# Routing sums placed later and local transposes regrouped in a fused attention and routed-block kernel

### Which function is being tuned?

```python
# x: (32, 512, 256); 16 heads of 16
x = _layernorm(x + attn(x))            # dense attention, 512x512 for each head
# second block, 8 heads of 64
light = local_attn(_ln(x), Wqkv, Wout_l)   # windows of 64 that see themselves and both neighbours
s_q, s_kv = x @ rt_q, x @ rt_kv            # routing sums, one number for each row and token
sq, iq = route(x, rt_q, 128); skv, ikv = route(x, rt_kv, 256)
heavy = heavy_attn(x[iq], x[ikv], skv, ...) * sq
x = _layernorm(x + where_selected(iq, heavy, null_q) + light)
```

### What was edited?

Three things are changed. The eight routing sums move from places 11 to 18 to places 17 to 24, and the transpose of their results moves from place 20 to 25. Their elementwise outputs, which nobody reads, go into `vl` instead of into four chunks of `qkl`. The four tiles at steps 1, 3, 5 and 6 of a pair move to steps 1, 2, 3 and 5, and the last two change places: step 3 has T 3 (copied by ScalarE) and step 5 has T 2 (copied by VectorE). The first pair's value projections come in the order 9, 8, 10, 11. The wait for the transposes that free a probability buffer names T 2 instead of T 3 for the odd head, as that is now the last of the two.

```diff
-        names += {5: ["aT 0"], 6: ["aT 1"], 8: ["y 0", "y 1"], 14: ["xl 0"], 15: ["xl 1"], 20: ["rt"], 63: ["O 3"]}.get(at_, [])
+        names += {5: ["aT 0"], 6: ["aT 1"], 8: ["y 0", "y 1"], 14: ["xl 0"], 15: ["xl 1"], 25: ["rt"], 63: ["O 3"]}.get(at_, [])
...
-            if step in (1, 3, 5, 6):
-                n = (1, 3, 5, 6).index(step)
+            if step in (1, 2, 3, 5):
+                n = {1: 0, 2: 1, 3: 3, 5: 2}[step]
                 names.append(f"T {4 * p - 4 + n}" if p else f"lp {(9, 8, 11, 10)[n]}")
...
-            junk = [qkl[:, chunk, E * a:E * (a + 1)] for chunk in (2, 3, 6, 7) for a in range(2)]
+            junk = [vl[:, chunk, E * a:E * (a + 1)] for chunk in range(4) for a in range(2)]
...
-                                    act.wait_ge(c_full, full(f, f"T {4 * ((h - 4) // 2) + 2 * (h % 2) + 1}"))
+                                    act.wait_ge(c_full, full(f, f"T {4 * ((h - 4) // 2) + h % 2 + 1}"))
...
-                                    if "prev" in has and 11 <= 4 * m + k < 11 + 2 * T:
+                                    if "prev" in has and 17 <= 4 * m + k < 17 + 2 * T:
-                                        r, t = divmod(4 * m + k - 11, T)
+                                        r, t = divmod(4 * m + k - 17, T)
```

### What did one profiled run look like?

One profiled execution on the slowest core, in us unless ns is written; L12 is line 12 of the kernel. 1 busy time (PEld: TensorE's weight loads), 2 busy tenths in 40 slices (PEclk: granted clock), 3 DMA queues, 4 the chain that ended last, 5 costly groups with the idle time before them and its releaser, 6 DMA issues. The chain is left out here.

```text
span 4950.7 us, 77232 instructions
## 1 busy us (share of the span) xinstructions
PE 4320.9 (87%) x27192; PEld 2662.4 (54%) x27192; DVE 3104.4 (63%) x6178; ACT 2535.9 (51%) x5404; POOL 1281.8 (26%) x1361
## 2 busy tenths in 40 slices
PE   3799999999999999999999999999998308999998
PEld 1355555555555555555555555555555207888887
DVE  3666666666666666666666666666663365666666
ACT  0455555555555555555555555555555413444443
POOL 1122222222222222222222222222221103444343
PEclk8899999999999999999999999999999759999998
DMA  3222211222111221122211222211200001222121
GB/s 108 74 69 72 65 61 61 65 67 68 62 61 61 66 70 61 61 71 72 65 61 61 64 69 66 64 61 61 63 23 18 6 21 60 75 75 75 61 75 60
DMA packets 192660, 307.37 MB, mean 62 GB/s; under 512 B 40416, under 2 KB 80288, under 8 KB 192288
## 3 DMA queue, kind: packets, MB, share of 16 engines
q1 hardware_dynamic: 192288, 302.48, 19.4%
HBM read 182.52 MB, written 117.70 MB: 61 GB/s over the span
## 5 line engine op out<-in xcount | busy, mean ns | idle before, releaser
L643 DVE TENSOR_REDUCE nmax<-PS 128x2 f32<-128x1024 f32 x1024 | 1252.1, 1223 | 703.1 <-PE PS L895 702.6
L554 ACT ACTIVATE probs<-PS 128x1024 f32<-128x1024 f32 x1024 | 1048.6, 1024 | 563.1 <-PE PS L882 559.8
L510 POOL TENSOR_TENSOR pl_own<-pl_own,recl 128x768 f32<-128x768 f32 x192 | 281.8, 1468 | 1164.1 <-DVE recl L705 1164.1
L882 PE MATMUL PS<-qs,ks 50*128 50x512 f32 x2048 | 516.5, 501 | 28.5 <-ACT probs L554 25.3
L749 PE MATMUL PS<-probs,vx 128*17 128x512 f32 x4096 | 540.3, 599 | 0.0
L895 PE MATMUL PS<-ks,qs 48*128 48x512 f32 x2048 | 441.4, 426 | 66.5 <-DVE nmax L643 47.7
L542 ACT ACTIVATE pl_own<-PS,nml 128x256 f32<-128x256 f32 (+1 forms) x768 | 337.9, 451 | 118.2 <-DVE nml L654 69.4
L882 PEld LDWEIGHTS PS<-qs,ks 50*128 50x128 f32 x2048 | 192.1, 184 | 361.5 <-issue 253.7
L857 PEld LDWEIGHTS PS<-qk,vl 128*64 128x64 f32 x2560 | 186.9, 136 | 192.7 <-ACT qk L594 170.5
L857 PE MATMUL PS<-qk,vl 128*64 128x256 f32 (+3 forms) x2560 | 223.0, 319 | 74.5 <-ACT qk L594 74.1
L196 PE MATMUL PS<-xlT,wl 128*128 128x512 f32 x512 | 226.3, 442 | 68.5 <-DVE xlT L711 68.5
(11 more groups left out here) (231 smaller groups left out, 8958.4 us busy)
## 6 DMA issues: line engine op xcount, KB each, us to landing
parts_d<-parts SPq DMA_DIRECT2D x256, 256.0 KB, 2.0
qs<-parts_d SPq DMA_DIRECT2D x768, 64.0 KB, 2.2
ks<-parts_d SPq DMA_DIRECT2D x768, 64.0 KB, 2.2
xT_s<-in_xT_dram SPq DMA_DIRECT2D x32, 512.0 KB, 3.7
xn<-in_x_dram SPq DMA_DIRECT2D x32, 512.0 KB, 3.8
norm_d<-xn SPq DMA_DIRECT2D x32, 512.0 KB, 2.6
light_d<-x SPq DMA_DIRECT2D x32, 512.0 KB, 3.1
norm<-norm_d SPq DMA_DIRECT2D x32, 512.0 KB, 4.8
```

Source lines behind the costliest of these rows:

```text
L510: nc.gpsimd.tensor_tensor(wide, wide, recl[:, h, 0:3].rearrange("p (j a) -> p j a", a=1) .broadcast_to([P, 3, 2 * P]), ALU.mult).then_inc( ...
L554: nc.scalar.activation(probs[:, 2 * (n % 3):2 * (n % 3) + 2, :], PS[:, 2:4, :], ACT.Exp).then_inc(s_p, 1)
L643: nc.vector.reduce_max(top[:, u // 2 % 4, u % 2, :], PS[:, 0:2, :], AX.X, negate=True).then_inc(s_max, 1)
L882: ins = nc.tensor.matmul(PS[:, 2 + a, :], ks[par][rows, slot, t * P:(t + 1) * P], qs[par][rows, slot, :], start=True, stop=True)
```

### How fast was the old version?

| | |
|---|---|
| time, median of 3 | 4965.06 us (4962.95 to 4969.4) |
| profiled execution: time, span | 4952.39 us, 4950.7 us |
| granted TensorE clock, mean | 0.961 |
| PE busy | 4320.9 us, 87% |
| DVE busy | 3104.4 us, 63% |
| ACT busy | 2535.9 us, 51% |
| POOL busy | 1281.8 us, 26% |
| routing sums and low part of the rows (VectorE) | L731, L711 (64 runs, 1049 ns median) |
| O product (TensorE) | L857 |

### Did it help?

The kernel now needs 0.58% less time.

The changed kernel takes 4937.6 us (median of 5 runs, 4935.05 to 4947.71) where the kernel before takes 4965.06 us (median of 5, 4962.95 to 4975.79): a ratio of 0.9942, 95% interval 0.9927 to 0.9957, or 27 us less. The profiled execution took 4938.74 us, with a span of 4937.0 us and a mean granted clock of 0.958.

The account below looks back on a forecast made before the run. The prediction took TensorE, above 90% busy through the 32 cycles, to bound the kernel where the change acts. Its terms, 22 - 10 + 35 = 47 us and a little for the matmul rate, gave 4910 us, range 4840 to 4975.

Parts of the forecast that it names:

- Sums: Ahead of the last xlT subtraction: moving the 0.82 us sum away saves 0.7 us in each of 31 cycles, 22 us.
- the earlier sums: Before the low part: these sums mostly overlap TensorE's wait for ScalarE's high part, so no saving was credited.
- Transpose of the sums: The routing transpose now follows the last sum closely and may wait 0.3 us, 10 us back.
- Transposes: In the 96 pairs: about 140 us of waits saved against about 105 us of new ones, 35 us net.
- some 0.7 us: Step 2 of a pair: new wait of the transpose until ScalarE's exponentials free its bank.
- 0.4 us more: Step 3 of a pair: estimated extra wait of the transpose for the other head's exponentials.
- the 105 forecast: New waits of the transposes at steps 2 and 3, about 105 us over 96 pairs.
- The other side: Two transposes behind ScalarE's exponentials and copies cost 1.6 us a pair, not 1.1, delaying scores: about 4980 us; slower 0.13.
- the matmul rate: Matmuls after the long low-part wait last 0.60 us instead of about 0.40; recovery not counted on, yet "a little" added.

### Why the prediction had the direction right and twice the size

**The main cause of the measured gain is the move of the routing sums out of VectorE's line ahead of the low part of the transposed rows, for which TensorE waits.** With that half of the change alone the kernel took 4936.3 us where the kernel before took 4963.3, 27 us less; the whole change brought 27 us as well (4937.6 against 4965.1). With the transposes' half alone the ratio was 0.9997 (0.9979 to 1.0014).

- *Sums, forecast 22 us saved from 0.7 us a cycle, because one sum stood ahead of the last subtraction of the low part.* The mechanism was right and the term too small. The interval of place 16, where TensorE waits for the low part, fell from 8.46 to 7.28 us on average, 1.18 us or 37 us over 31 cycles. Of this, 0.87 us is that VectorE ends the subtraction sooner. The sum was not directly ahead of it, as the forecast read the trace (the row maxima, 1.22 us, and a copy, 0.68 us, stand between them), but VectorE doesn't pause there, so the sum's 0.82 us counted in full. That the earlier sums would cost nothing was right for the first of the two subtractions: it starts 1.15 us into place 16 in both kernels. The other 0.31 us, 10 us over 31 cycles, is the lower granted clock behind the wait, which came in 10 of 28 cycles before and in 6 after. With the sums of places 14 to 16 moved and the first three left, place 16 gained nearly all of this (median 8.02 to 6.89 us, 6.73 with all eight moved), which shows which sums did the harm; one of the three stands between the two subtractions.
- *Transpose of the sums, forecast 10 us back.* Place 24 grew by 0.50 us, 16 us, of which 0.23 us is a wait for the last sum (0.3 us forecast). At its old place 20 the transpose cost nothing that shows. It can't stay there with late sums, though: in the two runs that left it at 20 and packed sums ahead of it, place 20 grew by 1.0 and 2.2 us, and the kernels took 4955 (no gain) and 4995 us.
- *Transposes, forecast 35 us net. This step failed: the sum of new waits, "some 0.7 us" at step 2 of a pair and "0.4 us more" at step 3, left out GpSimd.* What it named came true: the value product's wait fell from 74.1 to 0.9 us, and the transposes of steps 2 and 3 wait for ScalarE's exponentials by 0.57, 0.88 and 1.02 us in the three pairs, some 77 us in all against the 105 forecast. The places of the pairs became 1.29 us a cycle shorter, 40 us. But the first transposes behind a pair need GpSimd's normalisation, which starts only when the last exponentials and a reciprocal are done and takes 1.87 us for a head. TensorE had reached it 0.72 us after it was done; now it comes 1.9 us sooner (waits gone, and a tile moved ahead of the last scores), waits 1.16 us at place 58, and places 58 to 62 went from 8.14 to 9.30 us: 36 of the 40 us go back. With GpSimd normalising only 32 of each 256 columns, the changed kernel took 4898.7 us, ratio 0.9865 to before, and that stretch was 8.14 us again; the kernel before with the same cut stayed where it was (1.0006).
- *The other side, 4980 us because transposes packed behind ScalarE would cost 1.6 us a pair.* They cost 0.6 to 1.0 us a pair. ScalarE was not the one that took the gain back.

Sum of the intervals: 0.62 + 1.29 - 1.16 = 0.75 us a cycle, 23 us over 31 cycles, and 27 us timed with an interval of about 21 to 36 us. The forecast's own terms add up to 47 us; it said 55, with some 8 us for the matmul rate, on which it had said it would not count. The net term for the sums was too small by some 15 us (27 measured alone, 12 forecast), that for the transposes too large by some 30 (0.9997 alone, and 4 to 6.5 us by cycles, against 35). That the two errors partly cancelled is luck: the credit between the halves was the wrong way round.

### What carries over to other kernels?

Before a saving on the critical engine is counted, look at the next thing that engine will need and when that becomes ready. Here the regrouping brought TensorE to the first transpose behind the pairs 1.9 us sooner (1.08 us of waits gone, most of the rest work moved ahead). The third engine's chain behind it (exponentials, reciprocal, normalisation) had 0.72 us to spare, which no row of waits showed, because TensorE had always come after it; 1.16 us came back as a new wait. Work moved ahead of the scores brings the same risk as a wait removed: it no longer covers the chain that the scores start.

Small side work on an in-order engine belongs behind, not ahead of, the operation that the critical engine waits for, even where other work stands between, and spread out: packed into three places with their transpose right behind, the sums cost more (4995 us) than where they had been.

A time from fixed point to fixed point by place tells what a change is worth; totals of waits do not. With GpSimd normalising only 32 of each 256 columns, a wait of 0.97 us went at place 35, and the interval of place 36 grew by 1.00 us: it came back in full. And with the transposes' half alone the value product's 74 us of waits went, and the kernel took as long as before (ratio 0.9997).

### What did the runs show of the hardware?

The wait for the low part in the kernel after has two main sizes, 1.4 us in most cycles and 2.5 to 2.7 us in 9 of 28. Both come from the same subtraction on VectorE (L711, two SBUF inputs) with a subtraction on GpSimd beside it (L479). In the cycle around 1866 us of the kernel after VectorE took 0.68 us and GpSimd 1.83. In another cycle of the kernel after (timeline, same columns):

```profile
1749.96 1.26 POOL L479 TENSOR_TENSOR parts<-qk,parts 128x512 fp32r<-128x512 f32 x1 [1.15 <-DMA parts_d<-parts]
1749.99 1.78 DVE L711 TENSOR_TENSOR xlT<-oT,xlT 128x512 fp32r<-128x512 f32 x1
...
1751.91 0.47 PE L196 MATMUL PS<-xlT,wl 128*128 128x512 f32 x1 [2.51 <-DVE xlT L711]
```

Here it is VectorE that takes 1.78 us and GpSimd 1.26. The two start within 0.03 us of each other, and one of them is lengthened by most of the other's time (0.68 and 1.26 us where they are not), so that a cycle is 1.1 us longer or not by chance. In the 16 cycles in which GpSimd is the slower one and both overlap, VectorE starts from 0.002 us ahead of it to 0.018 us behind it by the trace; in the 9 in which VectorE is the slower one it starts 0.024 to 0.032 us behind. With the sums' move alone the two groups meet (up to 0.024 and from 0.023 us). In the kernel before, VectorE starts 0.78 us behind GpSimd in most cycles and takes 1.03 us. So the move of the sums traded this milder collision for a closer one: the last subtraction takes 0.68 us in place of 1.03 in most cycles and 1.78 in 9 of 28, and on average it gained nothing (1.08 and 1.06 us). This fits the Trainium skill, page "SBUF — State Buffer", section "Who interferes with whom": a VectorE instruction with two SBUF inputs and a GpSimd instruction that reads SBUF contend for a shared port pair, which one of them holds for its whole length, and the order of issue decides. The trace agrees in that exactly one of the two is lengthened in these 25 cycles, VectorE when it starts the later by 0.024 us or more; the order of issue itself the trace can't resolve. Taking the collision away was not tried; by estimate it is worth 9/28 of 1.1 us a cycle, some 11 us.

The granted clock falls to the lower of its two levels (1.2 GHz in place of 2.4) behind some of these waits. Two cycles of the kernel after (PE busy, weight loads, VectorE, ScalarE, GpSimd, granted clock, DMA share, GB/s), the first behind a wait of 1.40 us, the second behind one of 2.51 us:

```profile
1866.40:1869.80 3.40, 3.40 (x16) 2.32 (x17) 1.33 (x5) 1.75 (x3) 1.81 (x3) 1.00 0.40 150
1982.40:1985.80 3.40, 3.40 (x11) 1.83 (x9) 0.62 (x3) 0.81 (x2) 1.28 (x1) 0.51 0.42 155
```

The same matmuls that follow each other every 0.23 us in the first do so every 0.42 us in the second, which made place 16 up to 1.4 us longer. In the 28 cycles of each of these kernels it was never seen at place 16 where TensorE had waited 1.8 us or less for the low part; where it had waited 2.2 to 2.7 us it was seen in some cycles (10 of 28 in the kernel before, 12 with the transposes alone, 6 in the kernel after), not in all. So to shorten this wait also took away part of a cost that the row of waits doesn't hold.
